# A batched, two-stage lead-in for the keys of a cross-attention and mixture-of-experts kernel

**Trace summary.** How to read it: one execution, slowest core, us unless ns; L and a number is a source line. 1 busy time by engine, 2 the same in 40 slices (tenths; PEclk the granted TensorE clock), 3 DMA queues, 4 the chain that set the end, 5 groups by cost and what they waited for, 6 DMA issues and landing times.

```text
span 419.1 us, 9883 instructions
## 1 busy us (share of the span) xinstructions
PE 406.4 (97%) x3211; PEld 377.1 (90%) x3211; DVE 311.4 (74%) x690; ACT 287.4 (69%) x585; POOL 280.6 (67%) x271
## 2 busy tenths in 40 slices
PE   8999899989999999999999999999999999999993
PEld 3788676556999999999999999999999999999993
DVE  6579978985877677777777777867777777777772
ACT  2489876364767776767777676777676777777672
POOL 7007574647377667777776766776777777777775
PEclk9999969999999999999999999999999999999998
DMA  6948875654876777543433333343334343333333
GB/s 184 346 153 276 283 241 181 228 178 119 289 166 144 176 180 167 127 62 52 63 64 64 51 55 60 56 68 66 52 51 63 51 63 64 64 51 56 59 60 63
DMA packets 34625, 50.26 MB, mean 120 GB/s; under 512 B 3846, under 2 KB 26023, under 8 KB 34599
## 3 DMA queue, kind: packets, MB, share of 16 engines
q0 software_dynamic: 13440, 19.19, 27.4%
q1 hardware_dynamic: 19815, 29.84, 22.5%
q10 hardware_dynamic: 1344, 0.92, 0.7%
HBM read 32.24 MB, written 17.70 MB: 119 GB/s over the span
## 4 chain that ended last, share of the span: by engine, by line
PE 45%; POOL 24%; issue 16%; DVE 6%; DMA 3%; ACT 2%; POOLq 2%; SPq 0%; ACTq 0%; DVEq 0%
POOL out_rows L523 15%; PE GT L1269 11%; PE UP L1269 11%; PE Y L1297 10%; POOL xt L511 8%; PE W L1114 3%; PE S L1139 3%; PE O L1188 2%; PE XT L1259 2%; DMA xg<-in_x 2%; DVE xg L911 1%; DMA out_rows<-y,idx 1%; POOLq L60 1%; POOLq L540 1%; ACT ex L614 1%
## 5 line engine op out<-in xcount | busy, mean ns | idle before, releaser
L523 POOL DMA_INDIRECT out_rows<-y,idx x68 | 159.7, 2349 | 64.6 <-ACT y L685 51.1
L1057 DVE TENSOR_TENSOR gu<-raw,gu 128x1024 fp32r<-128x1024 f32 x70 | 85.8, 1226 | 62.7 <-ACT gu L661 58.4
L1269 PE MATMUL GT<-xtT,gu 128*128 128x256 f32 x828 | 113.4, 286 | 0.0
L1269 PE MATMUL UP<-xtT,gu 128*128 128x256 f32 x828 | 110.6, 283 | 0.0
L1269 PEld LDWEIGHTS UP<-xtT,gu 128*128 128x128 f32 x828 | 104.3, 192 | 0.0
L1269 PEld LDWEIGHTS GT<-xtT,gu 128*128 128x128 f32 x828 | 103.8, 191 | 0.1
L1297 PE MATMUL Y<-dn,hT 128*128 128x256 f32 x816 | 103.5, 283 | 0.0
L1297 PEld LDWEIGHTS Y<-dn,hT 128*128 128x128 f32 x816 | 100.4, 192 | 0.0
L511 POOL DMA_INDIRECT xt<-xn_rows,idx x74 | 75.2, 1017 | 27.4 <-issue 22.2
L661 ACT CAST gu<-raw 128x1024 fp32r x68 | 70.8, 1042 | 30.7 <-PE UP L1269 29.4
L1078 DVE TENSOR_TENSOR hid<-hid,UP 128x512 f32<-128x512 f32 x68 | 46.5, 684 | 9.7 <-PE UP L1269 9.7
(11 more groups left out here) (172 smaller groups left out, 396.8 us busy)
## 6 DMA issues: line engine op xcount, KB each, us to landing
raw<-in_weights SPq DMA_DIRECT2D x32, 384.0 KB
xn_rows<-pay SPq DMA_DIRECT2D x8, 528.0 KB, 3.4
xTg<-in_xT SPq DMA_DIRECT2D x8, 512.0 KB, 4.4
xg<-in_x SPq DMA_DIRECT2D x8, 512.0 KB, 6.2
out_rows<-xg SPq DMA_DIRECT2D x8, 512.0 KB, 4.1
xt<-xn_rows,idx POOLq DMA_INDIRECT x74
out_rows<-y,idx POOLq DMA_INDIRECT x68
kr<-in_ctx_rows SPq DMA_DIRECT2D x1, 308.0 KB
```

What stands on the lines that cost most here:

```text
L523: gp.indirect_dma_start(out=out, out_offset=bass.IndirectOffsetOnAxis(ap=idx[:, 2 * j + t:2 * j + t + 1], axis=0), in_=y[:, j % 2, t, :], ...
L1057: return tt(out=out, in0=whole, in1=high.bitcast(F32), op=ALU.subtract)
L1269: last = mm(bank[:, h * PT:(h + 1) * PT], gu[:, pw, q, c, w, h * P:(h + 1) * P], xtT[:, b, px, c], start=(h == 0 and c == 0 and n == 0), s ...
```

**Timings so far.**

| what | value |
|---|---|
| median of 3 runs | 418.43 us (418.42 to 422.58) |
| span of the profiled execution | 419.1 us |
| busy TensorE / its weight loads | 406.4 us / 377.1 us |
| busy VectorE / ScalarE / GpSimd | 311.4 / 287.4 / 280.6 us |
| DMA packets, bytes, mean | 34625, 50.26 MB, 120 GB/s |

**Computes.**

```python
def layer(x, ctx, lens, g_x, g_f, W, b, router_w, w_gate, w_up, w_down):
    q = layernorm(x)
    scores = q @ ctx.T / sqrt(256)
    scores = where((qpos >= lens) & (kpos >= lens), -1e13, scores)
    x = x + tanh(g_x) * (softmax(scores) @ ctx @ W.T + b)
    xf = layernorm(x)
    top_w, top_i = top_k(softmax(xf @ router_w.T), 2)    # weights normed to 1
    h = silu(xf @ w_gate[e].T) * (xf @ w_up[e].T)        # for the experts chosen
    return x + tanh(g_f) * sum(top_w * (h @ w_down[e].T))
```

**Modification.** Two semaphores take the place of `keys_loaded`. The keys and router rows of batch 0 are loaded first, those of the others behind the xT of group 1. VectorE makes the masks of batch 0, centres its keys, makes the other masks, and centres the other keys only after the maxima of group 0. TensorE has 12 fillers in place of 20 and then 7 ahead of the first transposes, 8 in place of 4 ahead of scores 1, and none in place of 3 ahead of attention 0; the other batches are transposed behind the transposes of group 0's exponentials, all into bank `L`, and one copy takes them to `krT`. ScalarE copies batch 0's transposed keys ahead of the Tanh of the gates and its table load.

```diff
@@ -350,12 +351,15 @@
             sp.sem_inc(hid_low, LOW0)
             sp.sem_inc(down_ready, DOWN0)
             sp.sem_inc(y_ready, Y_READY0)
-            sp.dma_start(kr[CTX:CTX + NE, :, :], router.unsqueeze(1).to_broadcast([NE, BATCH, D])
-                         ).then_inc(keys_loaded, 16)
-            sp.dma_start(kr[0:CTX, :, :], ctx_rows.rearrange("b k d -> k b d")).then_inc(keys_loaded, 16)
+            def load_keys(lo, hi, done):
+                sp.dma_start(kr[CTX:CTX + NE, lo:hi], router.unsqueeze(1).to_broadcast([NE, hi - lo, D])).then_inc(done, 16)
+                sp.dma_start(kr[0:CTX, lo:hi], ctx_rows[lo:hi].rearrange("b k d -> k b d")).then_inc(done, 16)
+
+            load_keys(0, 1, keys_first)
             load_xT(0)
             load_x(0)
             load_xT(1)
+            load_keys(1, BATCH, keys_rest)
             load_x(1)
             sp.wait_ge(scores_ready, 1)
             load_xT(2)
@@ -573,12 +577,12 @@
             load(wT_sb[:, :, 0:D], wT.rearrange("(c p) d -> p c d", p=P), values_loaded)
             load(ctxT_sb[:], ctxT.rearrange("(c p) k -> p c k", p=P), values_loaded)
             load(brow[:], b_row.to_broadcast([CTX, D]), bias_loaded)
+            act.wait_ge(krT_ready, 1)
+            nc.scalar.copy(krT[:, 0, :, 0:CTX + NE],
+                           M[:, 0:DC * (CTX + NE)].rearrange("p (c k) -> p c k", c=DC)).then_inc(krT_first, 1)
             act.wait_ge(gates_loaded, GATES)
             nc.scalar.activation(gates[:], graw[:], ACT.Tanh).then_inc(gates_ready, 1)
             nc.scalar.preload_act_table_set("natural_log_exp_and_others")
-            act.wait_ge(krT_ready, 1)
-            nc.scalar.copy(krT[:, 0, :, 0:CTX + NE],
-                           M[:, 0:DC * KR].rearrange("p (c k) -> p c k", c=DC)[:, :, 0:CTX + NE]).then_inc(krT_first, 1)
 
             def tiles_of(g):
 
@@ -746,7 +750,7 @@
             v.tensor_copy(lens_f[:], lens_i[:]).then_inc(setup_steps, 1)
             dve.wait_ge(setup_steps, 2)
             dve.wait_ge(mask_steps, 3)
-            for b in range(BATCH):
+            def masks(b):
                 ts(krow[:, b], kpos[:].rearrange("p t k -> p (t k)"), lens_f[:, b:b + 1], MASKED, ALU.is_ge, ALU.mult)
                 ts(qrow[:, b], qpos[:], lens_f[:, b:b + 1], None, ALU.is_ge).then_inc(masks_ready, 1)
 
@@ -760,20 +764,24 @@
             def after(step):
                 dve.wait_ge(dve_steps, step)
 
-            dve.wait_ge(keys_loaded, KEYS)
-            measured = mark(v.bn_stats(kst[:, 0], kr[:, 0]))
-            after(measured)
-            averaged = mark(v.bn_aggr(kmv[:, 0], kst[:, 0]))
+            masks(0)
+            dve.wait_ge(keys_first, KEYS)
+            after(mark(v.bn_stats(kst[:, 0], kr[:, 0])))
+            after(mark(v.bn_aggr(kmv[:, 0], kst[:, 0])))
+            ts(kr[:, 0], kr[:, 0], kmv[:, 0, 0:1], None, ALU.subtract).then_inc(keys_centred, 1)
             for b in range(1, BATCH):
-                measured = mark(v.bn_stats(kst[:, b], kr[:, b]))
-            after(averaged)
-            ts(kr[:, 0], kr[:, 0], kmv[:, 0, 0:1], None, ALU.subtract).then_inc(keys_centred, 1)
-            after(measured)
-            for b in range(1, BATCH):
-                averaged = mark(v.bn_aggr(kmv[:, b], kst[:, b]))
-            after(averaged)
-            for b in range(1, BATCH):
-                ts(kr[:, b], kr[:, b], kmv[:, b, 0:1], None, ALU.subtract).then_inc(keys_centred, 1)
+                masks(b)
+
+            def other_keys():
+                dve.wait_ge(keys_rest, KEYS)
+                for b in range(1, BATCH):
+                    measured = mark(v.bn_stats(kst[:, b], kr[:, b]))
+                after(measured)
+                for b in range(1, BATCH):
+                    averaged = mark(v.bn_aggr(kmv[:, b], kst[:, b]))
+                after(averaged)
+                for b in range(1, BATCH):
+                    ts(kr[:, b], kr[:, b], kmv[:, b, 0:1], None, ALU.subtract).then_inc(keys_centred, 1)
 
             dve.wait_ge(x_loaded[0], 16)
             for t in range(G):
@@ -882,10 +890,7 @@
             refine(0)
             after(reduced)
             negated_maxima(0)
-            for b, bank in enumerate((ET, O[:, 0], O[:, 1]), 1):
-                dve.wait_ge(krT_ready, b + 1)
-                v.tensor_copy(krT[:, b, :, 0:CTX + NE],
-                              bank[:, 0:DC * KR].rearrange("p (c k) -> p c k", c=DC)[:, :, 0:CTX + NE]).then_inc(krT_copied, 1)
+            other_keys()
             dve.wait_ge(gates_ready, 1)
             dve.wait_ge(bias_loaded, 16)
             ts(bias[:, 0:D], brow[:], gates[0:CTX, 0:1], None, ALU.mult)
@@ -895,6 +900,10 @@
             dve.wait_ge(bias_ready, 1)
             after(mark(ts(bias[:, D:OW], M[0:CTX, 0:RW], gates[0:CTX, 0:1], None, ALU.mult)))
             values(0)
+            dve.wait_ge(krT_ready, BATCH)
+            v.tensor_copy(krT[:, 1:BATCH, :, 0:CTX + NE],
+                          L[:, 0:(BATCH - 1) * DC * (CTX + NE)].rearrange("p (b c k) -> p b c k", b=BATCH - 1, c=DC)
+                          ).then_inc(krT_copied, 1)
             inverted = reciprocal_sums(0)
             first_variances(1)
             refine(1)
@@ -1114,13 +1123,14 @@
                     mm(bank[:], ones[:], ones[:].unsqueeze(1).to_broadcast([P, G, P]), start=True, stop=True)
 
             pe.wait_ge(ones_ready, 1)
-            keep_busy(20, W)
+            keep_busy(12, W)
             pe.wait_ge(pool_consts, 2)
 
-            def transpose_keys(b, bank):
+            def transpose_keys(b, bank, at):
                 pe.wait_ge(keys_centred, b + 1)
                 for c in range(DC):
-                    last = nc.tensor.transpose(bank[:, c * KR:c * KR + CTX + NE], kr[:, b, c * P:(c + 1) * P],
+                    here = at + c * (CTX + NE)
+                    last = nc.tensor.transpose(bank[:, here:here + CTX + NE], kr[:, b, c * P:(c + 1) * P],
                                                ident[0:CTX + NE, 0:CTX + NE])
                 last.then_inc(krT_ready, 1)
 
@@ -1129,7 +1139,7 @@
                 pe.wait_ge(masks_ready, b + 1)
                 pe.wait_ge(xT_loaded[q], 16 * (g // 2 + 1))
                 if b > 0:
-                    pe.wait_ge(krT_copied, b)
+                    pe.wait_ge(krT_copied, 1)
                 if g >= 2:
                     pe.wait_ge(exp_ready, g - 1)
                 at = g * G * P % SEQ // G
@@ -1140,14 +1150,11 @@
                                   start=False, stop=(c == DC - 1), skip_group_check=True)
                 last.then_inc(scores_ready, 1)
 
-            keep_busy(7, W)
-            transpose_keys(0, M)
+            transpose_keys(0, M, 0)
             keep_busy(1, W)
             pe.wait_ge(pool_consts, 3)
             pe.wait_ge(krT_first, 1)
             scores(0)
-            for b, bank in enumerate((ET, O[:, 0], O[:, 1]), 1):
-                transpose_keys(b, bank)
             pe.wait_ge(router_loaded, ROUTER)
 
             routerT = krT[:, 0, :, CTX:CTX + RW]
@@ -1156,7 +1163,7 @@
                     last = mm(L[:, dc * RW:(dc + 1) * RW], w_sb[:, c, dc * P:(dc + 1) * P], routerT[:, c],
                               start=(c == 0), stop=(c == DC - 1))
             last.then_inc(wr_ready, 1)
-            keep_busy(4, W)
+            keep_busy(8, W)
             scores(1)
 
             for c in range(DC):
@@ -1199,10 +1206,10 @@
                 mm(to, tri[:], picks[:, k], start=False, stop=True).then_inc(ranks_ready, 1)
 
             values(0)
-            pe.wait_ge(krT_copied, BATCH - 1)
             transpose_exp(0)
+            for b in range(1, BATCH):
+                transpose_keys(b, L, (b - 1) * DC * (CTX + NE))
             pe.wait_ge(vw_copied, 1)
-            keep_busy(3, W)
             attention(0)
             scores(2)
             transpose_exp(1)
```

More of the change, by code:

```diff
@@ L199, in moe_flamingo @@
         Y = pb("Y", [P, 2, 512], es)
-        keys_loaded = sem("keys_loaded")
+        keys_first = sem("keys_first")
+        keys_rest = sem("keys_rest")
         lens_loaded = sem("lens_loaded")
```

**Outcome.** New time over old: 1.0134, so slower.

The changed kernel takes 424.75 us (median of 5 runs, 423.24 to 427.89) against 418.43 us (median of 5 runs, 418.27 to 422.58): a ratio of 1.0134 with a 95% interval of 1.0093 to 1.0174, slower and clear of the noise. The ratios in this document leave out runs over 1.5% above the fastest of their kernel, and these are among the runs with the lowest clock, so a ratio understates what the clock cost; medians are of all runs. The mean granted clock of the five runs was 0.969 to 0.981; the profiled execution is the slowest of them (427.89 us, span 426.1 us).

A forecast was written before the change was run, and what follows sets the result against it. TensorE's in-order queue, partly filler, was taken to bound the lead-in until about 20 us: 2.0 + 0.3 - 0.9 + 0.8 = 2.2 us gained, 1.7 us after VectorE's share, giving 416.8 us, range 413.5 to 420.5.

The forecast's parts named there:

- The lead-in gets shorter: Start of the kernel: smaller first key transfer, fewer opening fillers and batch 0 alone bring scores 0 some 2 us sooner.
- the x tiles had little room to come sooner: Lead-in loads: x tiles, at 11.63 us before, can hardly come sooner as the same bytes share the DMA.
- VectorE takes some back: Lead-in: centring the other keys stands between group 0's maxima and the bias, leaving 1.7 of TensorE's 2.2 us.
- the 1.7 us forecast: Lead-in up to attention 0: gain estimated to remain from TensorE's 2.2 us after VectorE's added work.
- The three fillers ahead of attention 0, 0.82 us, go: TensorE's queue before attention 0: removing three fillers counted as a gain of 0.8 us.
- The rival: Start: gap behind twelve fillers keeps lead-in at half speed, adding some 5 us, ending at 422 us; slower by over 1%: 0.11.
- the 6.2 us forecast: Start of TensorE's queue: the twelve opening fillers were to end near 6.2 us, before full speed at 6.9 us.
- One chain of events, so most of this should reach the end: Group loop behind the lead-in: as one chain, it should pass most of the remaining 1.7 us to the end.

**Why the prediction was wrong.**

The prediction was 416.8 us, range 413.5 to 420.5, with 11% for slower by over 1%. Measured were 424.75 us, 1.34% slower (0.93 to 1.74%).

**The lead-in gets shorter: right, and under-sized.** Scores 0 were forecast some 2 us sooner and came 2.9 us sooner (7.55 for 10.45 us). That the x tiles had little room to come sooner was wrong: they came at 9.33 instead of 11.63 us.

**VectorE takes some back: right in place, and under-sized.** The prediction counted the work of centring the other keys and put the wait for their transfer at nothing. Both came to stand in the chain of waits: issued behind 1.5 MB of other loads, the keys landed 9.59 us after issue, VectorE stood idle for 1.27 us for them and then worked on them for 2.3 us (13.90 to 16.23 us). Behind it came group 1's means, group 1's squares on ScalarE and then the copy that attention 0 needs. About 1.25 us of the gain was left at attention 0 (18.36 for 19.61 us). That is near the 1.7 us forecast, but by luck: more was gained ahead of scores 0 and more was lost behind than forecast.

**The step that failed: "The three fillers ahead of attention 0, 0.82 us, go", counted as a gain.** The prediction took TensorE's own queue to be what ends last there, and it was not any more: TensorE had nothing to do from 16.65 to 18.36 us, as it waited for the copy at the end of the chain just told. Fillers taken out of that wait give nothing back, and the idle gap cost: the granted clock went from 1.00 to 0.50, that is from 2.4 to 1.2 GHz, at about 20.4 us and stayed there for about 24 us in the profiled execution. Scores took 3.66 us instead of 1.96, each attention's pair of output matmuls 1.05 us instead of 0.53, and attention 2 started 10.07 us later than before. The three fillers alone are not the whole of it: with only these put back the kernel took 427.54 us (4 runs, 421.04 to 430.53).

**The main cause is this fall of TensorE's clock behind an idle gap that the change opens**, not what the work and the transfers take by themselves. Three results carry it. With such a gap put into the kernel before and its transfers left alone, that kernel went from 418.12 to 423.75 us (ratio 1.0080, 1.0035 to 1.0126), and the clock fell to 0.50 at about 21 us in its profile. With seven fillers in the gap and four more at the start, the changed kernel kept 1.00 through the lead-in in its profile and took 419.94 us (1.0024, 0.9996 to 1.0052). With the four at the start alone, a gap of 1.05 us was left, the clock fell, and the time was 425.85 us (1.0141, 1.0090 to 1.0192). The number of fillers does not decide it: the kernel before with the gap and the changed kernel with both gaps filled have 32 each up to attention 0. And where the clock held, the change cost next to nothing: with the gap ahead of attention 0 filled alone, the three runs with a mean clock of 0.995 took 417.9 to 418.3 us, and runs of the kernel before at 0.995 beside them 416.5 to 418.4 us. From ratio to ratio, filling both gaps takes back 1.34 - 0.24 = 1.10 of the 1.34%, some 4.6 of 5.6 us, an estimate across separate series of runs.

**The rival was the right mechanism at the wrong place.** The prediction named the clock as the way to the other side, at the start, behind the cut opening fillers, at 422 us. That gap is real: in the changed kernel with the gap ahead of attention 0 filled, and in the one with the three fillers put back, the profiled execution stood idle for 1.30 and 1.18 us there and was at 0.50 from about 8 us. The twelve opening fillers had ended at 5.46 and 5.59 us in them, sooner than the 6.2 us forecast. In the profile of the changed kernel itself the gap was shorter (0.41 us) and the clock held. How much this gap adds in the changed kernel is not settled: filling the gap ahead of attention 0 alone gave 1.0031 (0.9978 to 1.0084), filling both 1.0024 (0.9996 to 1.0052), and these intervals overlap. The chance given to slower, 0.11, was too small, since the prediction went through the removed fillers without asking of each what TensorE would do in its place.

**"One chain of events, so most of this should reach the end": not borne out.** Even with both gaps filled no gain is seen (1.0024, 0.9996 to 1.0052). In that profile attention 3 starts 0.92 us ahead of before (40.32 for 41.24 us) and attention 4 1.34 us ahead (46.71 for 48.05), but the late low stretch also comes sooner, and the matmuls that list the rows start at 89.80 us against 89.88. Its runs with a mean clock of 0.992 or more took 417.7 to 420.0 us, as the kernel before did in such runs (417.3 to 420.4 us). Behind the list matmuls that profile falls back by 1.5 us: TensorE waits 0.70 and 1.26 us for gathered rows, where before it waited 0.36 us once. Where the lead goes in the runs with a high clock stays open, as no execution without any low stretch was profiled.

The Trainium skill, "TensorE: Matmul & The Clock Gate", section "What's actually happening", says that the throttled clock is the default and that activity releases it, and its section "HAM oscillation — how this bites in real kernels" that a wait inside a kernel can bring the low clock back. The traces here agree on the wait: 0.50 behind a gap of 1.71 us, 1.00 with the gap filled. On the release they agree less plainly, as TensorE shows as busy for all of some 24 us at 0.50. None of the sums above rests on it.

**What to carry to other kernels.**

Before taking dummy matmuls out, or moving a transfer that TensorE waits for indirectly, ask what TensorE will be doing in that time; if it is waiting, a filler there is nearly free (with seven of them in the gap attention 0 started at 18.69 us, without them at 18.35) and its removal can cost the clock for long behind. A gain in a lead-in is worth only what the next stage at full clock keeps of it, so compare milestones of the two timelines (here the start of each attention) rather than the end alone. When a transfer is put behind others on a queue, follow everyone who waits for its reader, not only the reader. Read the granted clock beside the busy share: a stretch at half clock shows as fully busy.

**What the runs showed of the hardware that was not expected.**

The low clock lasted about 24 us in the profile of the changed kernel (20.4 to 44.3 us), although TensorE shows as busy for 4.00 of every 4 us there. In the kernel before it lasted some 10 us, and with the three fillers put back, or with four fillers more at the start, the clock fell a second time after 50 us.

Not every gap is followed by a fall. In the same profile of the changed kernel TensorE stood idle for 1.19 us ahead of 62.02 us and for 1.73 us ahead of 96.49 us, and the clock stayed at 1.00 both times. What sets the gap at 16.65 us apart stays open.

The clock of the same kernel falls or does not fall from run to run. With only the gap ahead of attention 0 filled, three of ten runs had a mean clock of 0.995 and took 418 us, and seven had 0.975 to 0.984 and took 421.3 to 426.0 us; even the kernel before was at 0.98 in a few runs, with 422 to 423 us. The time of a run goes with its mean granted clock more closely than with the version of the kernel: over the 87 runs that list both, a straight line in the clock accounts for 92% of the variance of the time, the version for 59%. So a single run of any of them says little.
